# GpSimd issues the transfers that stack q, beside those of k on the sync engine

### What is the reference?

```python
def _mha(xq, xkv, wq, bq, wk, bk, wv, bv, wo, bo, mask):
    Hd = D // N_HEADS                      # 8
    q = (xq @ wq + bq).reshape(Bq, Sq, N_HEADS, Hd).transpose(0, 2, 1, 3)
    k = (xkv @ wk + bk).reshape(Bq, -1, N_HEADS, Hd).transpose(0, 2, 1, 3)
    v = (xkv @ wv + bv).reshape(Bq, -1, N_HEADS, Hd).transpose(0, 2, 1, 3)
    score = jnp.einsum('bhqd,bhkd->bhqk', q, k) / jnp.sqrt(jnp.float32(Hd))
    score = jnp.where(mask == 0, -jnp.inf, score)
    attn = jax.nn.softmax(score, axis=-1)
    ctx = jnp.einsum('bhqk,bhkd->bhqd', attn, v)
    return ctx.transpose(0, 2, 1, 3).reshape(Bq, Sq, D) @ wo + bo
```

### What was edited?

GpSimd issues transfers of q. In a0, a2 and a4 it issues all six: the three of part one at its step `queries`, the other three at its step `keys`. In a1, a3 and a5 it issues the three of part one, and SP the other three. They are counted on a semaphore of their own, and TensorE waits for both. SP issues k's six back to back in a0, a2 and a4. What follows k in SP's order there (weights after a0's keys, the row of lengths and expert weights in a2, expert weights in a4) follows without q's between.

```diff
@@ block.sync @@
                 def query_parts(st, part):
 
+                    if st.attn == "a1":
+                        sp.wait_ge(q_filled, 1)
+
                     what = QUERY_PARTS[part]
                     sp.wait_ge(sem[what], by[f"{st.attn}ql" if part else f"{st.attn}q"].end[what])
                     stack_dma(SQ, Q3[:, part, :], Q_BLOCKS[part], q_stacked)
 
                 def queries(st):
 
-                    if st.attn == "a0":
-                        sp.wait_ge(q_filled, 1)
-                    for part in ((0, ) if by[f"{st.attn}k"].s == 0 else (0, 1, 2)):
+                    for part in (() if by[f"{st.attn}k"].s == 0 else (1, 2)):
                         query_parts(st, part)
...
                         stack_dma(SK[n], key_parts(st)[:, part, :], blocks, k_stacked[n])
-                        if st.s == 0 and part:
-                            query_parts(st, part)
@@ block.tensor, maxima @@
                     if st.g == PICKED_GROUPS and k == 0:
-                        if new("q_stacked", 16 * len(K_ROWS) * (int(st.attn[1]) + 1)):
-                            pe.wait_ge(q_stacked, 16 * len(K_ROWS) * (int(st.attn[1]) + 1))
+                        own_keys, others = int(st.attn[1]) // 2 + 1, (int(st.attn[1]) + 1) // 2
+                        by_pool = len(K_ROWS) * own_keys + len(Q_BLOCKS[0]) * others
+                        by_sp = (len(K_ROWS) - len(Q_BLOCKS[0])) * others
+                        if by_sp and new("q_stacked", 16 * by_sp):
+                            pe.wait_ge(q_stacked, 16 * by_sp)
+                        if new("q_stacked_by_pool", 16 * by_pool):
+                            pe.wait_ge(q_stacked_by_pool, 16 * by_pool)
@@ block.gpsimd @@
+                def query_parts(st, part):
+
+                    what = QUERY_PARTS[part]
+                    pool.wait_ge(sem[what], by[f"{st.attn}ql" if part else f"{st.attn}q"].end[what])
+                    for r in Q_BLOCKS[part]:
+                        pool.dma_start(SQ[HD * r:HD * r + HD, :, :], Q3[HD * PICKED:, part, :]) \
+                            .then_inc(q_stacked_by_pool, 16)
+
+                def queries(st):
+
+                    if st.attn == "a0":
+                        pool.wait_ge(q_filled, 1)
+                    query_parts(st, 0)
+
+                def keys(st):
+
+                    if st.s == 0:
+                        query_parts(st, 1)
+                        query_parts(st, 2)
...
-                         "neg_split": neg_split}
+                         "neg_split": neg_split, "queries": queries, "keys": keys}
```

More of the change, by code:

```diff
@@ L748, in build @@
         q_stacked = nc.alloc_semaphore("q_stacked")
+        q_stacked_by_pool = nc.alloc_semaphore("q_stacked_by_pool")
         k_stacked = [nc.alloc_semaphore(f"k_stacked{i}") for i in range(K_SETS)]
```

### What did one profiled run look like?

One profiled execution on the slowest core, in us unless ns is written; L12 is line 12 of the kernel. 1 busy time (PEld: TensorE's weight loads), 2 busy tenths in 40 slices (PEclk: granted clock), 3 DMA queues, 4 the chain that ended last, 5 costly groups with the idle time before them and its releaser, 6 DMA issues. The chain is left out here.

```text
span 259.1 us, 5331 instructions; the slowest of 8 cores (257.2 to 259.1 us)
## 1 busy us (share of the span) xinstructions
PE 230.3 (89%) x1967; PEld 155.3 (60%) x1982; DVE 161.4 (62%) x582; ACT 128.5 (50%) x273; POOL 43.4 (17%) x117
## 2 busy tenths in 40 slices
PE   7659989799899999789887797997998999899995
PEld 3436566466575887456554464645755464599995
DVE  6877256995736865899577675567925692541111
ACT  6646732677136665155741212225782478464552
POOL 7074022010211110202213121210201021110000
PEclk9988999999999999999999999999999999999999
DMA  5240499620001230024010000002500100000000
GB/s 144 72 136 1 75 280 334 128 85 19 15 0 34 70 126 3 0 46 151 1 34 0 0 3 0 0 3 53 171 4 0 32 1 4 0 0 3 0 3 20
DMA packets 10369, 13.29 MB, mean 51 GB/s; under 512 B 1136, under 2 KB 7400, under 8 KB 10216
## 3 DMA queue, kind: packets, MB, share of 16 engines
q1 hardware_dynamic: 10200, 12.92, 18.0%
q10 hardware_dynamic: 144, 0.04, 0.1%
HBM read 10.40 MB, written 0.13 MB: 41 GB/s over the span
## 5 line engine op out<-in xcount | busy, mean ns | idle before, releaser
L1689 ACT ACTIVATE P<-ST 128x512 f32<-128x512 f32 (+1 forms) x96 | 51.5, 583 | 14.8 <-PE ST L1234 10.3
L2315 DVE TENSOR_REDUCE NEG<-SA 128x2 f32<-128x512 f32 x48 | 29.6, 680 | 1.9 <-PE SA L1182 1.8
L984 PE MATMUL SA<-max_pick,identb 128*128 128x512 bf16 x103 | 26.6, 379 | 0.5
L2311 DVE CUSTOM_DVE_ANT_0 HB<-SA,mask_q 128x256 f32<-128x256 f32 x64 | 23.1, 421 | 4.3 <-PE SA L1182 4.1
L1826 POOL TENSOR_TENSOR RS<-MV,minus_half 128x2 f32<-128x2 f32 x15 | 10.7, 716 | 70.1 <-DVE MV L2087 70.1
L1182 PE MATMUL SA<-PK,PQ 128*128 128x256 bf16 (+1 forms) x96 | 16.3, 269 | 5.7 <-ACT PQ L1664 2.3
L1773 ACT ACTIVATE HB<-ST,COL 128x256 f32<-128x256 f32 x32 | 15.0, 474 | 12.6 <-PE ST L1364 11.7
L1874 POOL TENSOR_SCALAR HL<-NEG 128x8 bf16<-128x8 f32 x24 | 5.7, 236 | 83.7 <-DVE NEG L2315 43.8
L1215 PE MATMUL ST<-PQ,PK 128*128 128x256 bf16 x96 | 18.8, 274 | 0.3 <-issue 0.2
L1664 ACT ACTIVATE PQ<-W,ones_row 64x512 bf16<-64x512 f32 x22 | 15.0, 682 | 8.0 <-PE W L1111 7.7
L1517 PEld LDWEIGHTS W<-EXPERT,HB 128*128 128x128 f32 x120 | 18.0, 191 | 1.4
(11 more groups left out here) (319 smaller groups left out, 468.9 us busy)
## 6 DMA issues: line engine op xcount, KB each, us to landing
EXPERT<-in_expert_mats SPq DMA_DIRECT2D x8, 512.0 KB, 5.4
ROW<-in_rows SPq DMA_DIRECT2D x1, 1348.0 KB
SQ<-Q SPq DMA_DIRECT2D x36, 32.0 KB
MAT<-in_mats SPq DMA_DIRECT2D x2, 512.0 KB, 9.5
MAT<-in_mats SPq DMA_DIRECT2D x1, 768.0 KB, 13.4
MAT<-in_mats SPq DMA_DIRECT2D x1, 704.0 KB, 5.3
SK<-K SPq DMA_DIRECT2D x18, 32.0 KB
ROW<-in_rows SPq DMA_DIRECT2D x1, 576.0 KB, 6.3
```

The lines of the kernel that those rows point to most:

```text
L984: pe.matmul(SA[0][:, :], identb[:, :], max_pick[:, :, :].rearrange("p j c -> p (j c)"), start=True, stop=True)
L1689: act.activation(P[:, *probs(st.g, st.k, 0, used)], ST[n % EXP_BANKS][:, 0:used], ACT.Exp, scale=ATTN_SCALE).then_inc(sem["prob"], 1)
L2311: ins = dve.tensor_tensor_reduce(out=masked_scores[:, 2 * (n % 2) + qt, :], in0=tile[:, qt, :], in1=mask_q[:, st.mask, qt, :], scale=1.0, ...
L2315: ins = dve.tensor_reduce(dst, tile, AX.X, ALU.max)
```

### What were the times without the change?

| what | before |
|---|---|
| time, median of 3 runs (lowest to highest) | 260.98 us (260.94 to 261.6) |
| the profiled execution's own time | 260.97 us |
| its span on the slowest core (core 2) | 259.1 us |
| busy: TensorE (PE), VectorE (DVE), ScalarE (ACT), GpSimd (POOL) | 89%, 62%, 50%, 17% |
| transfers SQ<-Q, issued by SP | 36 of 32 KB, 609 ns of SP each (median) |
| transfers SK<-K, SK<-K3S, SK<-K3M, issued by SP | 36 of 32 KB |
| a0: SP issues q's first, last transfer / first matmul on SQ | 6.65, 14.11 / 17.23 us |
| a2: the same | 79.33, 86.56 / 89.54 us |
| a4: the same | 173.53, 180.75 / 183.23 us |

### What was expected?

The prediction took TensorE's 1.5 us wait for q's transfers in a0 as all there was to gain. It summed 0.9 us gained in a0 and 0.2 us lost in a2 and a4 to 0.7 us: 260.3 us, range 258.9 to 263.6.

### Faster or slower?

The kernel now needs 0.74% less time.

| what | before | after |
|---|---|---|
| time, median (lowest to highest) | 260.96 us (260.81 to 261.6, 4 runs) | 259.24 us (259.12 to 259.38, 4 runs) |
| ratio, 95% interval | | 0.9926 (0.9903 to 0.9948) |
| span of the profiled execution, slowest core (core 2) | 259.1 us | 257.5 us (257.4 on its page) |
| spans of the eight cores | 257.2 to 259.1 | 256.7 to 257.5 |

A ratio is not the quotient of the two medians beside it: 259.38 over 261.19 is 0.9931, where the ratio of those runs is 0.9947.

What follows compares the result with a forecast made beforehand.

Steps and rivals of the forecast that it cites:

- cap on the gain: In a0, TensorE's one wait for q's transfers, before the first maxima of group 2: at most 1.5 us to gain.
- The change can gain in a0 alone: TensorE waits for q's transfers only in a0, 1.5 us; in the other attentions the stacks are there before it asks.
- The price of an issue on GpSimd: Bounded by GpSimd's gaps in a0, a2 and a4: six issues fit at up to about 1.1 us each.
- GpSimd's late splits of the maxima in a2 and a4: In the likeliest case, 0.2 us lost to the splits of a2 and a4.
- The way to slower: At 1.5 us an issue, a0 lands no earlier, splits in a0, a2, a4 come 2 to 2.5 us late: 264 us.
- 0.7 us if VectorE then sets the pace, at most 1.5; 0.9 in the sum: a0's gain: 0.7 us if VectorE's maxima set the pace after the stall, at most 1.5 us; likeliest 0.9 us.
- Weights issued earlier, nothing put on them: SP issues weights some 4 us earlier, sharing the DMA engines with q; no time was put on it.

### Why was the prediction right, and where its size was off?

The main cause: in a0 TensorE waited for the stacks of q and k, since the sync engine issued all twelve transfers one after another (6.65 to 14.72 us), and with two engines issuing, this wait is gone. With a0's transfers moved alone the kernel took 259.35 us, against 260.74 for the kernel before on the same chip; with the others moved alone 260.85. On another chip, with all moved but a wait of 1.5 us put back at that place, it took 261.66, against 261.19 before and 259.38 with the whole change.

The forecast was a gain of 0.7 us (260.3 us), and the measured one is 1.7 (259.24 us). The mechanism was right, and the size was forecast at less than half of what came. The prediction's own cap on the gain, 1.5 us, ends at 259.5; that the measured time lies in its range is owed to a lower end of 258.9 that no term of its sum reaches, and so in part to luck.

- **The change can gain in a0 alone.** Right, by the two halves of the change: nothing beyond the noise with a0 left as it was.
- **The price of an issue on GpSimd.** No row of before had one; the prediction bounded it by the gaps and took 1.1 us. It is 0.61 in the mean and 0.56 in the median. The sum was mis-sized here: the 0.2 us set down as lost to GpSimd's late splits of the maxima in a2 and a4 are nothing, as GpSimd idles 3.1 and 3.4 us before them. The way to slower, at 1.5 us an issue, was far off.
- **0.7 us if VectorE then sets the pace, at most 1.5; 0.9 in the sum.** Right for a single core. On cores whose clock didn't fall, the median span went from 257.7 us (321 cores in 43 runs) to 257.0 (160 cores in the 20 runs of the whole change and of a0's part alone), 0.7 us. The prediction had that from VectorE's 0.74 us of idling in the wait; the rest of the wait is given back to VectorE's pace, 0.73 us from the first matmul on the stacks to the next transfer of maxima (7.30 us before, 8.03 after).
- **What the sum left out.** The time is that of the slowest of eight cores. Two terms are missing, and so the cap of 1.5 us was no cap: 1.72 was measured. First, the slowest core stood 0.95 us above the median core in the runs of before in which no clock fell, and stands 0.55 above it with the change. That the wait was another on each core (5.90 to 7.37 us from a0's first maxima to the first matmul on the stacks, now 5.52) is a likely reason, but it is not shown: in the profiled execution of before, the slowest core at full clock, core 5, had waited least (0.2 us) and had reached a0's maxima last (11.92 us, the others 9.76 to 10.74). Second, behind the wait the clock of some core fell to half for about 3.4 us, which costs that core 1.67 us; 18 of 43 runs have a core with the mean clock that marks this. By medians, both chips together: all runs of before 260.87, those without a lowered clock 260.45, the 20 runs with the change 259.30. So about 0.4 us are the clock's, and of the other 1.15 about 0.7 are every core's and 0.4 the spread's; this is a split of medians, no more. With the kernel of before and TensorE kept busy in the wait by five unused products, no core's clock fell in 12 runs, and the time was 260.54 us against 260.74 on the same chip: the fall goes with the idle wait, but its worth in the median, 0.2 to 0.4 us, is not clear of the noise (ratio 0.9989, 0.9965 to 1.0013). The row PEclk of the page of before showed the fall in its third and fourth slices; the prediction didn't read it.
- **Weights issued earlier, nothing put on them.** Right as far as a gain goes: with them early and TensorE's wait put back, the time was 0.5 us above that of before.

On core 2 of before the granted clock is 0.50 (1.2 of 2.4 GHz) in each of the six windows of 0.5 us from 17.5 to 20.5 us and 1.00 from 21.0 on, behind 2.5 us in which TensorE was busy for 0.97. The Trainium skill, in "TensorE: Matmul & The Clock Gate", Part 1, has the same two levels, and has activity as what holds the upper one; the kernel with the wait filled agrees, with 2.16 us busy in the same window and a clock of 1.00 behind it.

The Trainium skill, "DMA: Bandwidth & Descriptors", section "Issuing engines are not separate DMA queues", says that issuing on several engines saves only the time that the sequencer takes to issue. The trace agrees: 12 issues of 0.61 us in a row, 8.1 us of the sync engine, became six beside six, 4.1 us. That issue time was what TensorE waited for here.

What stays open: why the clock falls on one core and not on another with the same wait. With the wait put back, core 5 and core 6 both waited 1.5 us, TensorE was busy for 0.90 and 0.78 us of the same 2.5, and only core 6 fell; with a0 left as before, a core that waited 2.08 us kept its clock beside one that fell after 1.53. Open too is what spreads the cores ahead of a0, where they differ by up to 2.2 us before and 0.8 after.

### What carries over to other kernels?

Where an engine waits for a burst of small transfers, look whether their issues stand back to back on one queue; a second issuing engine halved the time here (8.1 to 4.1 us), and its own work had gaps that held the 0.6 us a transfer. Only the burst that something waits for is worth moving: of the 27 moved here the six of a0 gave the gain, and the 21 of a1 to a5 none that could be measured.
Price a wait of TensorE on the slowest core of many runs: the spread between cores and the clock behind the wait made 1.7 us of the 0.7 that one core's rows promised.

### What was not expected of the hardware?

- A transfer of 32 KB inside SBUF costs GpSimd 561 ns (median; 810 at most) to issue, the sync engine 609. It lands 2.7 us after its issue (median; 2.2 to 4.3). The Trainium skill, "DMA: Bandwidth & Descriptors", "Latency and other measured facts", has about 1 us to the first byte from GpSimd and 0.6 from the sync engine; no row here shows the first byte, only the landing.
- One wait of 1.5 us, after shorter ones, was followed on 23 of 88 cores (11 runs with the wait put back) by the mean clock of 0.993 that marks the fall, and a stream of unused products of 1.1 us in such a wait on none of 96 cores (12 runs).
- In their first microseconds cores ran the same products at different speeds, with a granted clock of 1.00 on record: the first four with weights took 0.68 us on core 2 before and 1.19 on core 2 after and on core 5 before.
